# Attention over gathered keys: block-diagonal operands against 32x32 tiles, with batches taken in pairs

**Trace summary.** How to read it: one execution, slowest core, us unless ns; L and a number is a source line. 1 busy time by engine, 2 the same in 40 slices (tenths; PEclk the granted TensorE clock), 3 DMA queues, 4 the chain that set the end, 5 groups by cost and what they waited for, 6 DMA issues and landing times.

```text
span 123.5 us, 2897 instructions
## 1 busy us (share of the span) xinstructions
PE 111.2 (90%) x932; PEld 81.7 (66%) x932; DVE 91.1 (74%) x259; ACT 83.4 (68%) x291; POOL 78.3 (63%) x80
## 2 busy tenths in 40 slices
PE   6999999979999999185996998999989999999971
PEld 3364667679988875174865777687768777777550
DVE  6498999899895740769757899768997775665751
ACT  4009232957888880697988687896777987988520
POOL 8457787778878778788778787787778784000000
DMA  3998695423667530221312104013022030010102
GB/s 62 419 412 273 206 191 169 121 85 93 178 202 240 145 85 6 61 62 33 85 28 55 44 14 130 19 43 95 10 75 63 10 104 18 0 50 0 42 0 85
DMA packets 9134, 12.38 MB, mean 100 GB/s; under 512 B 4482, under 2 KB 6665, under 8 KB 8992
## 3 DMA queue, kind: packets, MB, share of 16 engines
q0 software_dynamic: 3552, 6.12, 18.2%
q1 hardware_dynamic: 5136, 3.97, 10.6%
q10 hardware_dynamic: 432, 2.11, 4.4%
HBM read 13.42 MB, written 2.36 MB: 128 GB/s over the span
## 4 chain that ended last, share of the span: by engine, by line
PE 58%; issue 10%; ACT 10%; POOL 9%; DVE 6%; DMA 4%; POOLq 0%; ACTq 0%; DVEq 0%
PE bank L959 10%; PE bank L794 6%; PE bank L1015 5%; PE bank L820 5%; PE bank L957 4%; PE bank L883 4%; PE bank L998 4%; POOL hist L352 4%; PE bank L942 4%; PE bank L983 3%; POOL qkv L347 2%; POOL hist L341 2%; DMA hist<-new_rows,patch_idx 2%; PE bank L938 2%; DMA new_rows<-qkv 2%
## 5 line engine op out<-in xcount | busy, mean ns | idle before, releaser
L352 POOL DMA_INDIRECT hist<-new_rows,patch_idx x32 | 33.0, 1032 | 9.8 <-issue 9.8
L341 POOL DMA_INDIRECT hist<-cache,hist_idx x32 | 32.4, 1011 | 10.8 <-issue 9.1
L452 ACT ACTIVATE early<-bank,negmax 128x160 f32<-128x160 f32 x64 | 24.6, 389 | 9.9 <-DVE negmax L708 8.6
L708 DVE TENSOR_REDUCE negmax<-bank 128x2 f32<-128x320 f32 x32 | 15.6, 489 | 11.5 <-PE bank L959 10.1
L959 PE MATMUL bank<-early,qbd 128*128 128x160 f32 x128 | 22.6, 299 | 0.0
L959 PEld LDWEIGHTS bank<-early,qbd 128*128 128x128 f32 x128 | 19.3, 191 | 0.0
L442 ACT COPY early<-bank 128x384 f32<-128x384 f32 (+2 forms) x36 | 15.7, 441 | 0.5 <-PE bank L942 0.5
L957 PE MATMUL bank<-bad,sel_sb 128*128 128x320 bf16 x32 | 9.8, 306 | 6.3 <-ACT early L442 3.2
L452 ACT ACTIVATION_READ_ACCUMULATOR early<-bank,negmax 128x1 f32 x64 | 12.6, 196 | 0.0
L942 PE MATMUL bank<-cst,early 128*128 128x128 f32 x64 | 12.3, 273 | 0.0
L957 PEld LDWEIGHTS bank<-bad,sel_sb 128*128 128x128 bf16 x32 | 3.1, 96 | 12.9 <-issue 8.2
(11 more groups left out here) (149 smaller groups left out, 222.1 us busy)
## 6 DMA issues: line engine op xcount, KB each, us to landing
early<-xT ACTq DMA_DIRECT2D x1, 1024.0 KB, 7.4
new_rows<-qkv SPq DMA_DIRECT2D x4, 256.0 KB, 2.8
out<-junk SPq DMA_DIRECT2D x8, 128.0 KB, 1.7
low_sb<-low SPq DMA_DIRECT2D x2, 320.0 KB, 7.2
cst<-const ACTq DMA_DIRECT2D x1, 525.5 KB, 4.3
hist<-cache,hist_idx POOLq DMA_INDIRECT x32, 3.1
Wqkv_sb<-WqkvT ACTq DMA_DIRECT2D x1, 512.0 KB, 3.5
hist<-new_rows,patch_idx POOLq DMA_INDIRECT x32, 2.5
```

The costliest lines, as they stand in the source:

```text
L341: nc.gpsimd.indirect_dma_start(hist[:, b, :], None, cache, bass.IndirectOffsetOnAxis(ap=hist_idx[:, b:b + 1].bitcast(U32), axis=0)).then_i ...
L352: nc.gpsimd.indirect_dma_start(hist[:, b, :], None, new_rows, bass.IndirectOffsetOnAxis(ap=patch_idx[:, b:b + 1].bitcast(U32), axis=0), bo ...
L452: nc.scalar.activation(Pr[:, n % 8, h, :], S_ps[n % 2][:, h, :], ACT.Exp, bias=negmax[:, n % 4, h:h + 1], accum_out=esum[:, g % 2, HH * j ...
L708: nc.vector.tensor_reduce(negmax[:, n % 4, :], S_ps[n % 2], AX_X, ALU.max, negate=True).then_inc(v_max, 1)
```

**Old kernel.**

- median of 3 runs: 126.52 us (125.53 to 127.04)
- profiled execution, its own time: 125.54 us
- span of the profile: 123.5 us
- TensorE busy (matmul): 111.2 us, 90%
- VectorE busy: 91.1 us, 74%
- ScalarE busy: 83.4 us, 68%
- GpSimd busy: 78.3 us, 63%
- share of the chain that ended last: TensorE 58%, issue 10%, ScalarE 10%, GpSimd 9%, VectorE 6%, DMA 4%

**Task.**

```python
k_blocks = k_blocks.at[blk, :, off, :].set(k.transpose(0, 2, 1, 3))
v_blocks = v_blocks.at[blk, :, off, :].set(v.transpose(0, 2, 1, 3))
k_all = k_blocks[block_tables].transpose(0, 2, 1, 3, 4).reshape(Bx, G, -1, HD)
v_all = v_blocks[block_tables].transpose(0, 2, 1, 3, 4).reshape(Bx, G, -1, HD)
qg = q.reshape(Bx, G, GSZ, Tx, HD)
scores = jnp.einsum('bghtd,bgsd->bghts', qg, k_all) * SCALE
allowed = (kpos <= pos) & (kpos > pos - WINDOW)
p = jax.nn.softmax(jnp.where(allowed, scores, -jnp.inf), axis=-1)
o = jnp.einsum('bghts,bgsd->bghtd', p, v_all)
return jnp.einsum('bto,do->btd', o, Wo)
```

**Modification.**

- Scores: for each batch and head of two, four matmuls of 32x32 weights on the diagonal of the array, straight from the transposed queries; one copy of 128x256 on VectorE replaces four copies of 32x256 into the block-diagonal operand.
- Row sums: four 32x32 tiles instead of one 128x128 matrix. New values: four 32x32 tiles for each batch, into the place that the batch's values then add to. The new probabilities and the row sums leave PSUM in one copy of 128x512 on ScalarE.
- TensorE goes through the batches in pairs: both scores, sums of the group before, new values and values of two batches (eight batches behind), both steps, then queries, keys, probabilities and output rows, then the two masks for the next pair. Outputs alternate between two PSUM banks.
- Before the loop: the rotation of the second pair of query tiles and three of the four query square sums come ahead of it, square roots and the table load for the exponential are in another order, four matmuls on ones are gone, as are two memsets.
- Gathers: 23 instead of 26 ahead of the patches, and nine behind them, in the order 1, 1, 2, 1, 2, 1, 1, 0.

```diff
-EARLY = 26
+EARLY = 23
+LATE = (1, 1, 2, 1, 2, 1, 1, 0)
...
-                if EARLY + i < B:
-                    gather(EARLY + i)
+                for b in range(EARLY + sum(LATE[:i]), EARLY + sum(LATE[:i + 1])):
+                    gather(b)
...
-                nc.scalar.copy(rsum_wide[P // 2:, g % 2, :], rsum_ps[P // 2:])
-                for j in range(BT // 2, BT):
-                    rows = slice(T * j, T * j + T)
-                    last = nc.scalar.copy(PTbd[rows, g % 2, :, j, :, :], PTn_by_head(rows))
-                last.then_inc(a_ptn, 1)
-
-            qbd_out(0)
+                nc.scalar.copy(sums_PTn[:, g % 2, :], bank[5][:, :]).then_inc(a_ptn, 1)
+
             q_root(2)
+            step_out(-2)
             q_root(3)
-            step_out(-2)
+            nc.scalar.activation(unread[:], eps[:], ACT.Exp)
             step_out(-1)
-            nc.scalar.activation(unread[:], eps[:], ACT.Exp)
...
+            rotate(0, HH * G, 0).then_inc(v_q, 1)
             q_sums(1)
-            rotate(0, HH * G, 0).then_inc(v_q, 1)
+            rotate(0, HH * G, 1, range(3))
+            q_sums(2)
+            rotate(0, HH * G, 1, (3,)).then_inc(v_q, 1)
...
-                for j in range(G // 2):
-                    rows = slice(HD * j, HD * j + HD)
-                    last = nc.vector.tensor_copy(qbd[rows, g % 2, :, j, :],
-                                                 bank[2][rows, 0:HH * P].rearrange("p (n t) -> p n t", t=T))
-                last.then_inc(v_qbd, 1)
+                nc.vector.tensor_copy(qT[:, g % 2, :, :], qT_ps).then_inc(v_qT, 1)
...
                 for h in range(HH):
-                    last = nc.tensor.matmul(S_ps[n % 2][:, h, :], qbd[:, g % 2, BT * h + j, :, :].rearrange("p g t -> p (g t)"),
-                                            ring[:, n % 8, HH * WINDOW:], start=False, stop=(h == HH - 1))
+                    for k in range(G):
+                        rows = slice(HD * k, HD * k + HD)
+                        last = nc.tensor.matmul(S_ps[n % 2][rows, h, :], qT[rows, g % 2, h, T * j:T * j + T],
+                                                ring[rows, n % 8, HH * WINDOW:], start=False, stop=(h == HH - 1))
...
+                for k in range(G):
+                    rows = slice(HD * k, HD * k + HD)
+                    nc.tensor.matmul(rsum_ps[rows], cv("group")[rows, rows],
+                                            rdiag[rows, g % 2, :, :].rearrange("p n t -> p (n t)"), start=True, stop=True)
...
+                rows = slice(T * j, T * j + T)
                 for k in range(G):
-                    last = nc.tensor.matmul(bank[6][HD * k:HD * k + HD, 0:BT * HH * T],
-                                            qkv[:, g, QW + KW + HD * k:QW + KW + HD * k + HD],
-                                            PTbd[:, g % 2, k, :, :, :].rearrange("p b h t -> p (b h t)"), start=False, stop=True)
-                return last
+                    cols = slice(T * k, T * k + T)
+                    nc.tensor.matmul(O_ps[j % 2][cols, j // 2], qkv[rows, g, QW + KW + HD * k:QW + KW + HD * k + HD],
+                                     PTn[rows, g % 2, :, cols], start=True, stop=False)
...
             queries_in(0)
             new_keys_in(0)
+            mask(0)
+            mask(1)
             step_in(-2)
-            step_in(-1)
             pe.wait_ge(s_wo, 16)
-            for n in range(B + 6):
-                g, k = divmod(n, BT)
-                if n < B:
-                    scores(n)
-                if k == 2 and g + 1 < TILES:
+            for pair in range(B // 2 + 4):
+                g, late = divmod(pair, 2)
+                both = (2 * pair, 2 * pair + 1)
+                for n in both:
+                    if n < B:
+                        scores(n)
+                    if n == 0:
+                        step_in(-1)
+                if late and 1 <= g <= TILES:
+                    sums_in(g - 1)
+                for n in both:
+                    if 8 <= n < B + 8:
+                        new_values(n - 8)
+                for n in both:
+                    if 8 <= n < B + 8:
+                        values(n - 8)
+                for n in both:
+                    if n < B + 2:
+                        step_in(n)
+                if not late and g + 1 < TILES:
+                    queries_in(g + 1)
+                if not late and g + 1 < TILES:
                     new_keys_in(g + 1)
-                if k == 2 and 1 <= g <= TILES:
+                if late and 1 <= g <= TILES:
                     new_probs_in(g - 1)
-                if n < B + 2:
-                    step_in(n)
-                if k == 1 and g + 1 < TILES:
-                    queries_in(g + 1)
-                if 6 <= n < B + 6:
-                    values(n - 6)
-                if k == 3 and 10 <= n < B:
-                    rows_out((n - 10) // BT)
-            rows_out(TILES - 2)
+                if not late and g >= 3:
+                    rows_out(g - 3)
+                for n in both:
+                    if n + 2 < B:
+                        mask(n + 2)
             rows_out(TILES - 1)
```

More of the change, by code:

```diff
@@ L216, in cond_resid_kernel @@
         hist = sb("hist", [P, B, 2 * KW])
-        qbd = sb("qbd", [P, 2, HH * BT, G, T])
+        qT = sb("qT", [P, 2, HH, P])
         negmax = sb("negmax", [P, 4, HH])
@@ L226, in cond_resid_kernel @@
         Pr_new = sb("Pr_new", [P, 2, HH, BT, T])
-        PTbd = sb("PTbd", [P, 2, G, BT, HH, T])
-        rsum_wide = spare[:, 0:2 * BT * HH * T].rearrange("p (g n) -> p g n", g=2)
-        oT = spare[:, 2 * BT * HH * T:4 * BT * HH * T].rearrange("p (g h b t) -> p g h b t", g=2, h=HH, b=BT)
+        sums_PTn = sb("sums_PTn", [P, 2, 2 * HH * P])
+        PTn = sums_PTn[:, :, 0:HH * P].rearrange("p s (h k) -> p s h k", h=HH)
+        rsum_wide = sums_PTn[:, :, HH * P:]
+        oT = spare[:, 0:2 * BT * HH * T].rearrange("p (g h b t) -> p g h b t", g=2, h=HH, b=BT)
         res = junk[:].rearrange("p m s -> p (m s)")[:, 0:2 * D].rearrange("p (g n) -> p g n", g=2)
@@ L252, in cond_resid_kernel @@
         s_out = [sem(f"s_out{g}") for g in range(2)]
-        z_ones, z_M, z_qbd, z_PTbd = map(sem, ("z_ones", "z_M", "z_qbd", "z_PTbd"))
+        z_ones, z_M = map(sem, ("z_ones", "z_M"))
         v_chain = sem("v_chain")
@@ L283, in cond_resid_kernel @@
         S_ps = [bank[i][:, 0:HH * KEYS].rearrange("p (h k) -> p h k", h=HH) for i in (0, 1)]
-        qT_ps = bank[2][:, 0:HH * P].rearrange("p (h k) -> p h k", h=HH)
+        qT_ps = bank[7][:, 0:HH * P].rearrange("p (h k) -> p h k", h=HH)
         step_ps = [bank[3][:, 0:STEP_W], bank[4][:, 0:STEP_W]]
         PTn_ps = bank[5][:, 0:HH * P].rearrange("p (h k) -> p h k", h=HH)
-        def PTn_by_head(rows):
-            return PTn_ps[rows].rearrange("p h (g t) -> p g h t", g=G)
         rsum_ps = bank[5][:, HH * P:2 * HH * P]
-        O_ps = bank[6][:, 0:BT * HH * T].rearrange("p (b h t) -> p b h t", b=BT, h=HH)
-        res_ps = [bank[7][:, 0:D]] * (TILES - 1) + [bank[0][:, 0:D]]
-        kn_ps = bank[7][:, D:D + P]
+        O_ps = [bank[i][:, 0:2 * HH * T].rearrange("p (b h t) -> p b h t", b=2, h=HH) for i in (6, 2)]
+        res_ps = [bank[2][:, D:2 * D]] * (TILES - 1) + [bank[0][:, 0:D]]
+        kn_ps = bank[7][:, HH * P:HH * P + P]
         block = ctx.enter_context(nc.Block())
@@ L330, in _ @@
             nc.gpsimd.memset(M_sb[:], 0.0).then_inc(z_M, 1)
-            nc.gpsimd.memset(qbd[:], 0.0).then_inc(z_qbd, 1)
             pool.wait_ge(s_int, 16)
@@ L429, in _ @@
                 nc.scalar.copy(x1[:, j, :], x3_ps[j % 2]).then_inc(a_x3, 1)
-                if j == 3:
+                if j == 2:
                     q_root(0)
-            q_root(1)
+                if j == 5:
+                    q_root(1)
             def step_out(m):
@@ L453, in exps @@
                                          accum_out=esum[:, g % 2, HH * j + h:HH * j + h + 1]).then_inc(a_exp, 1)
[L455 to L462, removed]
-                    rows = slice(HD * j, HD * j + HD)
-                    last = nc.scalar.copy(qbd[rows, g % 2, :, j, :],
-                                          bank[2][rows, 0:HH * P].rearrange("p (n t) -> p n t", t=T))
-                last.then_inc(a_qbd, 1)
             def new_probs_out(g):
@@ L473, in new_probs_out @@
                     act.wait_ge(p_o, BT * (g - 1))
-                    act.wait_ge(v_o, g - 1)
-                elif g == 0:
-                    act.wait_ge(z_PTbd, 1)
-                nc.scalar.copy(rsum_wide[P // 2:, g % 2, :], rsum_ps[P // 2:])
-                for j in range(BT // 2, BT):
-                    rows = slice(T * j, T * j + T)
-                    last = nc.scalar.copy(PTbd[rows, g % 2, :, j, :, :], PTn_by_head(rows))
-                last.then_inc(a_ptn, 1)
-            qbd_out(0)
+                    act.wait_ge(v_o, 2 * (g - 1))
+                nc.scalar.copy(sums_PTn[:, g % 2, :], bank[5][:, :]).then_inc(a_ptn, 1)
             q_root(2)
```

(130 more changed lines are left out.)

13 lines of the change are left out of this document (3 added, 10 removed).

**Effect.** Slower: a run takes 5.9% more time than it did.

The changed kernel is slower: a ratio of 1.0587 to the kernel before, with a 95% interval of 1.0494 to 1.068, or about 7.4 us on 126. The median of all four executions is 135.78 us (132.72 to 137.34) against 126.59; executions over 1.5% above the fastest of their kernel, here the two at 137 us, are left out of every ratio. The profiled execution took 132.72 us, with a span of 130.6 against 123.5.

The account below looks back on a forecast made before the run. TensorE was taken to bound the steady stage at 8.06 us per group of four batches. Gains of 3.5 us at start and end against 1.3 lost in the groups gave -2.2 us: 124.3 us, range 120.0 to 128.2.

Parts of the forecast that it names:

- the start: Before the loop: with three gathers fewer ahead, patches begin about 2.3 us sooner and first scores follow by about as much.
- the groups: Steady loop: groups of four batches take 8.1 to 8.5 us against 8.06, 0 to 2.5 us lost over six groups.
- the end's shorter copies 0.5: After the loop: shorter copies at the end may give a gain of 0.5 us.
- the first two groups: Start of the loop: the first two groups, free of expanded copies and rotations, may give 0.7 us more.
- the one forecast: Late pair: scores, sums, values, step, ring copy, exponentials and mask in sequence, 4.1 us where half a group took 4.03.
- New values were taken too low: Loop, TensorE: new values in small tiles cost about what the values cost, 0.65 us for four batches, near the old price.
- The strongest way to slower: Loop: small tiles do not overlap fully, scores cost 0.65 and groups 8.9 us, about 129 us; slower overall had chance 0.27.

**Why the prediction was wrong.**

The prediction was 124.3 us (120.0 to 128.2), faster; the kernel became slower by 5.9%, about 7.4 us.

The main cause is the end. Behind the last scores the kernel before needed 10.5 us; the changed kernel needs 15.5 us even where the granted clock is full, and 16.7 us in its profiled execution, where the clock fell to 0.52. So about 5 of the 7 us are the end at a full clock, and 1.2 us more in that execution are the clock. It comes from the order of the pairs: values run eight batches behind the scores in place of six, and the last probabilities are transposed behind the values, steps and output rows of earlier groups, 6.8 us after the last scores at a full clock where the kernel before took 3.1. With the new keys' transposition moved to the second pair of a group the kernel took 1.0374 times the time before, with an end of 15.45 us. With the values also put back to six batches behind, the last probabilities came 4.3 us after the last scores, the end took 13.0 us and the ratio was 1.0181. The kernel before with nothing but its values eight batches behind took 1.0301 times its time; its end grew from 10.5 to 12.5 us and its loop by 2.4.

The forecast was -3.0 us for the start, +1.3 for the groups and -0.5 for the end. In the two profiles the changed kernel is 1.3 us late at the scores of batch 16, gains 0.4 back up to the last scores, and loses 6.2 behind them: 7.1 us of span.

- The step that failed first was the end: "the end's shorter copies 0.5" (a gain of 0.5 us). I priced the copies that the change shortens and not the work that it leaves for the end, though the diff showed the loop running four pairs beyond the last scores with values of eight batches earlier. The term was to be -0.5 us and was +6.2 in the two profiles, +5 at a full clock. Behind the last scores the copies' saving counts for little: there the values wait for the copy of their group's probabilities (1.53 and 0.67 us) and for the addition of the row before (0.36), and the last output rows wait for the product by the row sums (0.70).

- The start was the second step that failed: it was to give 2.3 us and the first two groups 0.7. The first scores did come 4.9 us sooner (47.41 against 52.32), but nothing of it lasted to batch 16, whose scores came 1.3 us later than before. The error was to count an earlier start as an earlier end. The loop's pace up to there is GpSimd's: the first patch begins 2.0 us sooner, but the fifth at 74.58 us, before at 74.72, and the eighth 1.8 us later, with the gathers taken from in front now between the patches (one more by the fifth, 1.26 us, and three more in all). TensorE also asks for the next group's new keys already in the first pair, ahead of scores that do not need them, and stood 6.2 us for them in four waits. With this request moved to the second pair 2.7 us came back (1.0587 to 1.0374), while 3.1 us turned up as a wait for patches and 1.3 more as a wait for VectorE's copy. This is the second cause, with its size not settled: in the two profiles only 0.5 us of the gain lies ahead of the end of the last scores, and 1.3 us is the clock at the end; in two other executions with the changed kernel's loop the last scores came some 2 us later than in its own profile, after one more such wait.

- Groups of 8.1 to 8.5 us in the loop were right: 8.22 us, against 8.16 for the same three groups before. The chain that sets it is the one forecast: TensorE stands 0.65 to 0.71 us in each second pair of the steady loop for the mask whose bank the exponentials still hold. Small tiles do not slow the scores: 1.03 us for a pair, 1.08 before. New values were taken too low, at 0.65 us a group and near the old price: they took 0.88 (0.44 for two batches), where the old ones took 0.43. TensorEngine Tiling (Array Packing), Key Properties, in the Trainium skill says that small tiles work independently and in parallel; the trace agrees, with 32 records of 32x160 in the time of eight of 128x160. The same section of the Trainium skill also says that a change of tiling mode drains TensorE; the trace shows no pause for it: in the chain the 128x128 mask ends at 84.23 us, and the scores' tiles begin at 84.23.

- The strongest way to slower was named as small tiles that do not overlap fully, at 129 us. The result lay beyond it, by another way.

- The clock is a smaller part. TensorE stood 1.53 us at the end, and the granted clock was 0.62 and 0.52 in the four microseconds from 118 on, near its lower level of 0.5 (1.2 GHz; full speed is 2.4). With matmuls on ones in this wait the clock stayed at 1.00 there and the end shrank by 1.2 us, to 15.5; the time did not fall measurably (1.0627). That the wait made the clock fall is not shown: with the new keys moved the same wait stood there (1.54 us), and the clock stayed at 1.00.

What stays open: with the new keys late and the values six batches behind, 1.8% remain. The end of 13.0 us is still 2.5 us longer than before: 1.2 us up to the transposition of the last probabilities and 1.3 behind it, which no run took further apart. That run changed the lag and the order of sums and probabilities at once, so the two are not told apart. The gathers' new order was not run by itself; that it gives the lead back is read from the two traces. Whether ending the changed kernel in another order and with another use of its banks could come out below the kernel before was not tried.

**What to carry to other kernels.**

In a loop with a pipelined lag, count what still stands in the queue when the last input of the pipeline is done: here two batches of lag were worth 2.0 us of end in the kernel before and, with the order that went with them, 2.4 in the changed one, while the steady loop of 32 batches had saved nothing to pay for it. An earlier start is worth what the slowest feeder allows: look at when that feeder's later items come, not its first. In an in-order queue, put an operation that waits for a transfer as late as its consumer permits, not where it is tidy.

**What the runs showed of the hardware.**

The clock fell where I had not expected it in a kernel that is busy 84% of the time, and the same stretch could run at either level in different executions. In the changed kernel a pair of scores at 53.0 us took 1.80 us, after a wait of 2.08 us, and 1.03 later; the granted clock was 0.50 (1.2 GHz) from 54.0 to 55.5 us. In the run with two matmuls on ones at the end, whose code is the same up to there, it was 1.00 (2.4 GHz) from 50 to 58 us. With both changes of order together (new keys in the second pair, and the last probabilities first behind the last scores) the granted clock was 0.50 from 124 us to the end in the profiled execution, of 131.20 us against a median of 129.14, and the last output rows took 2.04 us where they take 1.10 at the full clock.

The same indirect gather varied by enough to matter. That of the seventh group's new keys was issued in 1.03 us at 91.40 in the changed kernel, and nobody waited for it; with nothing changed but TensorE's order after the last scores it was issued in 1.39 us at 91.89, and TensorE stood until 97.09 for it, 2.02 us.
